# Reordering VectorE's side work in an attention layer, with the output bias moved from GpSimd to VectorE

**Profiler page.** How to read it: one execution, slowest core, us unless ns; L and a number is a source line. 1 busy time by engine, 2 the same in 40 slices (tenths; PEclk the granted TensorE clock), 3 DMA queues, 4 the chain that set the end, 5 groups by cost and what they waited for, 6 DMA issues and landing times.

```text
span 315.7 us, 5331 instructions; the slowest of 8 cores (311.9 to 315.7 us)
## 1 busy us (share of the span) xinstructions
PE 288.7 (91%) x2051; PEld 87.3 (28%) x2051; DVE 166.6 (53%) x359; ACT 258.5 (82%) x292; POOL 25.3 (8%) x73
## 2 busy tenths in 40 slices
PE   8787779989999989999599899999999999999972
PEld 8553112212133311321112232212222122232641
DVE  6885767555534131479837762251059704652381
ACT  3587476989999998999679799999999999988321
POOL 6020002010000010132000000000000001000060
PEclk9998798999999999999889999999999999999998
DMA  4662215202035002210213100002000000000004
GB/s 108 150 183 71 74 45 140 79 0 83 2 68 151 2 0 84 54 32 3 84 34 91 43 2 0 2 0 86 1 0 2 0 2 0 2 0 2 0 0 141
DMA packets 15702, 14.39 MB, mean 46 GB/s; under 512 B 2020, under 2 KB 15664, under 8 KB 15672
## 3 DMA queue, kind: packets, MB, share of 16 engines
q1 hardware_dynamic: 15256, 13.73, 15.9%
q10 hardware_dynamic: 416, 0.26, 0.3%
HBM read 9.70 MB, written 4.19 MB: 44 GB/s over the span
## 4 chain that ended last, share of the span: by engine, by line
PE 73%; ACT 10%; DVE 5%; issue 5%; DMA 4%; POOL 1%; SPq 0%; DVEq 0%; ACTq 0%
PE banks L1346 34%; PE banks L1322 18%; ACT probs L1218 9%; PE banks L1382 6%; PE banks L1396 4%; PE banks L1418 2%; DMA w_qkv<-in_w_qkv_t 2%; DMA xin<-in_x 2%; PE banks L1411 2%; PE banks L1373 1%; PE banks L1424 1%; PE banks L1525 1%; PE banks L1478 1%; PE banks L1249 1%; PE banks L1484 1%
## 5 line engine op out<-in xcount | busy, mean ns | idle before, releaser
L1218 ACT ACTIVATE probs<-banks 128x1024 f32<-128x1024 f32 x256 | 242.7, 1040 | 28.9 <-PE banks L1322 26.4
L1346 PE MATMUL banks<-probs,vs 128*32 128x512 f32 x1024 | 138.1, 614 | 6.6 <-DVE probs L886 4.5
L1322 PE MATMUL banks<-qs,ks 49*128 49x512 f16 x512 | 81.6, 388 | 1.8 <-DVE ks L803 0.3
L1346 PEld LDWEIGHTS banks<-probs,vs 128*32 128x32 f32 x1024 | 20.7, 108 | 60.3 <-ACT probs L1218 34.5
L1322 PEld LDWEIGHTS banks<-qs,ks 49*128 49x128 f16 x512 | 16.2, 94 | 66.2 <-ACT probs L1218 39.3
L831 DVE TENSOR_SCALAR qk_f<-banks,bias_qk 128x512 f32<-128x512 f32 x10 | 7.5, 751 | 35.0 <-PE banks L1382 34.9
L1382 PE MATMUL banks<-xt,ws 128*128 128x512 f16 x60 | 19.4, 418 | 6.0 <-issue 4.2
L886 DVE TENSOR_TENSOR probs<-probs,allowed 128x576 f32<-128x576 f32 (+2 forms) x36 | 23.4, 678 | 0.5 <-ACT probs L1218 0.2
L847 DVE SCALAR_TENSOR_TENSOR vs<-banks,bias_v 128x128 f32<-128x128 f32 x32 | 7.1, 283 | 25.0 <-PE banks L1396 25.0
L1396 PEld LDWEIGHTS banks<-ws,xt 128*128 128x128 f16 x192 | 11.3, 100 | 20.3 <-issue 17.3
L1396 PE MATMUL banks<-ws,xt 128*128 128x128 f16 x192 | 15.3, 224 | 0.7 <-issue 0.7
(11 more groups left out here) (175 smaller groups left out, 204.5 us busy)
## 6 DMA issues: line engine op xcount, KB each, us to landing
ks<-k_parts SPq DMA_DIRECT2D x42, 64.0 KB, 2.4
xin<-in_x SPq DMA_DIRECT2D x5, 512.0 KB, 7.1
k_parts<-parts SPq DMA_DIRECT2D x8, 256.0 KB, 2.5
qs<-q_parts SPq DMA_DIRECT2D x18, 64.0 KB, 2.4
q_parts<-parts SPq DMA_DIRECT2D x4, 256.0 KB, 2.4
w_qkv<-in_w_qkv_t SPq DMA_DIRECT2D x3, 256.0 KB, 6.7
out<-xin SPq DMA_DIRECT2D x4, 128.0 KB, 2.5
out<-xin SPq DMA_DIRECT2D x1, 512.0 KB, 3.2
```

What stands on the lines that cost most here:

```text
L1218: act.activation(probs[:, u % RING, 2 * slot:2 * slot + 2].rearrange("p c q -> p (c q)"), score_banks(2 * u + slot).rearrange("p c q -> p ...
L1322: last = pe.matmul(score_banks(slot)[:, e], ks[rows, pair, kb * P:(kb + 1) * P], qs[rows, pair, qc * CHUNK:(qc + 1) * CHUNK], start=True, ...
L1346: last = pe.matmul(banks[32 * c:32 * c + 32, out_bank(g)], vs[:, kb, at:at + 2 * HD], probs[:, u % RING, c], start=begin, stop=end)
```

**Timings so far.**

- time, median of 3: 316.5 us (316.47 to 317.2)
- profiled execution: 317.53 us, its span 315.7 us (cores 311.9 to 315.7)
- TensorE matmul busy: 288.7 us, 91%
- ScalarE busy: 258.5 us, 82%; the exponentials of L1218 alone 242.7 us
- VectorE busy: 166.6 us, 53%
- GpSimd busy: 25.3 us, 8%
- idle of ScalarE ahead of L1218: 28.9 us, of which 26.4 us ended by the scores of L1322
- chain that ended last: PE 73%, ACT 10%, DVE 5%, issue 5%, DMA 4%

**Reference program.**

```python
x = input_embeddings                    # (4, 2048, 256) f32, 16 heads of 16
h = layernorm(x)
q, k, v = split(h @ in_proj_weight.T + in_proj_bias)
scores = (q / 4) @ k.T                  # per head
scores = where((j <= i) & (j >= i - 16), -inf, scores)   # a band of 17 keys is masked out
x = x + (softmax(scores) @ v) @ out_proj_weight.T + out_proj_bias
h = layernorm(x)
x = x + tanh(h @ weight @ aux_weight1 @ aux_weight2 + bias)
```

**Modification.** VectorE's order within a unit becomes: finished output bank, masks, spare banks, division step. A mask is taken two units before its weighing where the lag is four or three, and one unit before where it is two. Chunk 1 of x is transposed beside unit 1 and no longer beside unit 2, two warming matmuls there go away, and its high halves are all written before its low halves, so that the projection may begin on the high ones. The ranges of the first two projections are reduced at unit 5 and no longer behind projection 2. The output bias is added to x by VectorE in four pieces, at units 43, 44, 66 and 67, where GpSimd added it in two. In the tail, transpose 2 is issued ahead of projection 1, transpose 3 and the test's transpose ahead of projection 2, and VectorE finishes the range test before it normalises tile 3.

```diff
@@ -99,7 +99,7 @@
 GUARD_AFTER = QK_ORDER.index((K, 0, 1))
 QK_FIRST = 2
 WARM_UP = 22
-WARM_AFTER, WARM_BEFORE_SCORES, WARM_BESIDE = 4, 4, {0: 4, 1: 2}
+WARM_AFTER, WARM_BEFORE_SCORES, WARM_BESIDE = 4, 4, {0: 4}
 
 
 SQUARE = 32
@@ -111,8 +111,8 @@
 BEFORE = -1
 SPARE_WORK = (
     (("v", 0, 0), (BEFORE,) * 8),
-    (("turn", 1, 0), (2,) * 4),
-    (("turn", 1, 1), (2,) * 4),
+    (("turn", 1, 0), (1,) * 4),
+    (("turn", 1, 1), (1,) * 4),
     (("qk", 2), (3,) * 6),
     (("qk", 3), (5, 5, 5, 6, 6, 6)),
     (("v", 1, 0), (8, 8, 8, 9, 9, 9, 10, 10)),
@@ -160,6 +160,9 @@
 RSQRT_BEHIND = {1: 2, 3: 3}
 WRITE_GUARD_AT = 55
 SPLIT_REST_AT = 7
+FIRST_RANGES_AT = 5
+RANGE_ORDER = [QK_FIRST, 0, 1, *range(QK_FIRST + 1, len(QK_ORDER))]
+ADD_BIAS_AT = {43: (0, 0), 44: (0, 1), 66: (1, 0), 67: (1, 1)}
 F_STATS_AT, F_NORMALISE_AT, TAIL_JOIN_AT, WORST_AT = 114, 116, 118, 123
 BIAS_SPLIT_AT = 98
 
@@ -186,6 +189,11 @@
 
 def weighed_at(u):
     return u + lag(u)
+
+
+def masked_at(u):
+
+    return weighed_at(u) - 2 if lag(u) > 2 else weighed_at(u) - 1
 
 
 def segment_of(u):
@@ -507,6 +515,7 @@
 
         spare_filled = sem("spare_filled")
         spare_emptied = sem("spare_emptied")
+        turn_high = sem("turn_high")
 
         context_done = sem("context_done")
         biased = sem("biased")
@@ -646,13 +655,6 @@
 
                 pool.wait_ge(products_ready, hg + 1)
                 pool.tensor_tensor(bound[:], product_max[:], half_power[:], ALU.pow).then_inc(bound_ready, 1)
-
-            def add_bias(c):
-
-                pool.wait_ge(x2_in[c], 16)
-                pool.wait_ge(bias_in, 2 * 16)
-                pool.tensor_tensor(x2[c], x2[c], keep["bias_o"][:].unsqueeze(1).to_broadcast([P, TPC, EMB]), ALU.add
-                                   ).then_inc(biased, 1)
 
             pool.memset(warm, 1.0).then_inc(warm_ready, 1)
             pool.memset(keep["minus_half"][:], -0.5).then_inc(consts, 1)
@@ -691,9 +693,6 @@
                     rsqrt(RSQRT_BEHIND[n])
                 if n == guard_numbers[1]:
                     bound_of(1)
-                if n == guard_numbers[1] + 1:
-                    for c in range(QCHUNKS):
-                        add_bias(c)
             pool.wait_ge(f_stats_done, 1)
             finished(pool.tensor_tensor(f_var_eps[:], f_mean_var[:, :, 1], keep["eps"][:], ALU.add))
             pool.tensor_tensor(f_rstd[:], f_var_eps[:], keep["minus_half"][:], ALU.pow).then_inc(f_rstd_done, 1)
@@ -774,6 +773,14 @@
 
                 dve.tensor_reduce(largest[:, n:n + 1], qk_f[:, n % QK_BUFFERS], AX.X, ALU.max,
                                   apply_absolute_value=True).then_inc(ranged, 1)
+
+            def add_bias(c, pair):
+
+                dve.wait_ge(x2_in[c], 16)
+                dve.wait_ge(bias_in, 2 * 16)
+                tiles = x2[c][:, 2 * pair:2 * pair + 2]
+                dve.tensor_tensor(tiles, tiles, keep["bias_o"][:].unsqueeze(1).to_broadcast([P, 2, EMB]), ALU.add
+                                  ).then_inc(biased, 1)
 
             def multiply_maxima(hg):
 
@@ -819,13 +826,24 @@
                         dve.tensor_copy(f_xt[:, :, tokens], both).then_inc(spare_emptied, 1)
                     else:
                         high, low = (xt[:, work[1], part, :, tokens] for part in (HIGH, LOW))
-                        settled(dve.tensor_scalar(high, both, SCALE_UP, None, ALU.mult))
+                        dve.tensor_scalar(high, both, SCALE_UP, None, ALU.mult).then_inc(turn_high, 1)
+                        if work == ("turn", 1, 0):
+
+                            return
+                        if work == ("turn", 1, 1):
+                            dve.wait_ge(turn_high, 1)
+                            dve.scalar_tensor_tensor(
+                                out=xt[:, 1, LOW, :, 0:2 * P], in0=banks[:, SPARE_BANK[number - 1]].rearrange("p (k i) -> p k i", k=HALVES),
+                                scalar=SCALE_UP, in1=xt[:, 1, HIGH, :, 0:2 * P], op0=ALU.mult, op1=ALU.subtract
+                            ).then_inc(spare_emptied, 1)
+                        dve.wait_ge(turn_high, 2 * work[1] + pair - 1)
                         dve.scalar_tensor_tensor(out=low, in0=both, scalar=SCALE_UP, in1=high, op0=ALU.mult,
                                                  op1=ALU.subtract).then_inc(spare_emptied, 1)
                 elif kind == "qk":
                     n = work[1]
                     which, c, hg = QK_ORDER[n]
-                    dve.wait_ge(ranged, n - QK_BUFFERS + 1)
+                    if n >= QK_BUFFERS:
+                        dve.wait_ge(ranged, RANGE_ORDER.index(n - QK_BUFFERS) + 1)
                     if n - QK_BUFFERS in guard_numbers:
                         dve.wait_ge(squared, 2 + guard_numbers.index(n - QK_BUFFERS) + 1)
                     dve.tensor_scalar(qk_f[:, n % QK_BUFFERS], bank, SCALE_DOWN * (HD ** -0.5 if which == Q else 1.0),
@@ -834,9 +852,6 @@
                     dve.wait_ge(qk_copied, n + 1)
                     dve.sem_inc(spare_emptied, 1)
                     split(n)
-                    if n == QK_FIRST:
-                        for first in range(QK_FIRST):
-                            take_range(first)
                     take_range(n)
                 elif kind == "v":
                     c, hg = work[1:]
@@ -860,7 +875,7 @@
                     c, hg, pair = work[1:]
                     tiles = x2[c][:, 2 * pair:2 * pair + 2]
                     if hg == 0 and pair == 0:
-                        dve.wait_ge(biased, c + 1)
+                        dve.wait_ge(biased, 2 * c + 2)
                     dve.tensor_tensor(tiles, tiles, tiles_of(bank), ALU.add).then_inc(spare_emptied, 1)
                 elif kind == "ffn":
                     pair = work[1]
@@ -1009,17 +1024,22 @@
                 for g in range(len(SEGMENTS) - 1):
                     if switch(g + 1) == u:
                         evacuate(g)
+                for v in range(UNITS):
+                    if masked_at(v) == u and MASKS[v + 1] > MASKS[v]:
+                        mask(v)
                 for work, at in SPARE_WORK:
                     if at[-1] == u - 1 > BEFORE:
                         take_spare(work)
                 for p, g in enumerate(PASS_SEGMENT):
                     scale_pass(p, u - switch(g + 1))
-                for v in range(UNITS):
-                    if weighed_at(v) - 1 == u and MASKS[v + 1] > MASKS[v]:
-                        mask(v)
+                if u == FIRST_RANGES_AT:
+                    for n in range(QK_FIRST):
+                        take_range(n)
                 if u == SPLIT_REST_AT:
                     for n, columns in enumerate(REST_COLUMNS):
                         split_weights(2 + n, columns)
+                if u in ADD_BIAS_AT:
+                    add_bias(*ADD_BIAS_AT[u])
                 if u == WRITE_GUARD_AT:
                     shift_of(1)
                     write_guard(1)
@@ -1129,10 +1149,10 @@
             tail_normalise(2)
             dve.wait_ge(tail_checked, 1)
             settled(dve.tensor_reduce(worst[:, 2:3], tail_fine[:], AX.X, ALU.min))
-            tail_normalise(3)
-
             settled(dve.tensor_scalar(bad[:], worst[:], -1.0, 1.0, ALU.mult, ALU.add))
             dve.tensor_reduce(any_bad_here[:], bad[:], AX.X, ALU.max).then_inc(checked, 1)
+            tail_normalise(3)
+
             tail_sum(0)
             dve.wait_ge(all_bad, 1)
             settled(dve.tensor_reduce(any_bad[:], all_of_bad, AX.X, ALU.max))
@@ -1377,6 +1397,8 @@
                     if i == 0 and hg:
                         pe.wait_ge(w_low, 4)
                     if i == 0 and c:
+                        pe.wait_ge(turn_high, 2 * c)
+                    if i == pieces - HALVES and c:
                         pe.wait_ge(spare_emptied, emptied_after("turn", c, 1))
                     w_part, x_part = PRODUCTS[half]
                     last = pe.matmul(bank, ws[:, w_part, k, weight_columns(which, hg)], xt[:, c, x_part, k],
@@ -1533,12 +1555,12 @@
             tail_out(3)
             tail_project(0)
             tail_turn(1)
+            tail_turn(2)
             tail_project(1)
-            tail_turn(2)
-            tail_project(2)
             tail_turn(3)
             pe.wait_ge(checked, 1)
             pe.transpose(all_of_bad, any_bad_here[:], ident[:]).then_inc(all_bad, 1)
+            tail_project(2)
             tail_project(3)
 
     return Part(fast_sync, fast_pool, fast_vector, fast_scalar, fast_tensor)
```

**Forecast.** TensorE and ScalarE were taken as both nearly full, so stalls were summed: 2.5 + 0.5 + 4 + 3.5 + 0.7 = 11.2 us, less 0.7 us, is 10.5 us, giving 306.0 us, range 302.5 to 310.5.

**After the run.** Faster: a run takes 3.7% less time than it did.

The changed kernel takes 305.06 us (304.35 to 305.34), the kernel before 316.49 us on the same chip: a ratio of 0.963 with a 95% interval of 0.9604 to 0.9656, or 11.4 us less. The forecast was 306.0 us in a range of 302.5 to 310.5.

The account below looks back on a forecast made before the run.

Parts of the forecast that it names:

- Bias: Stretched VectorE scaling beside GpSimd's 4.70 us bias, then ScalarE idles: moved to VectorE's free turns, 3.5 us back.
- Later masks: Weighings other than unit 1's wait 4.5 us for masks, three times; 4 us of that should go.
- Early units: Unit 1's weighing and ScalarE wait behind late masks: masks first and ranges moved give 2.5 us, earlier transposes 0.5 us.
- the transposes: Chunk 1, earlier: removes a TensorE wait, but unit 4's scores also need guard rows, so only 0.5 us counted.
- Tail: Transposes, copy and projection in series per tile; one tile ahead saves 0.7 us, net of tile 3's later normalisation.
- The deduction of 0.7 us for new waits: Taken off the 11.2 us sum, since some stalls overlap with ScalarE's own work or open new waits.
- The other side, 318.5 us: Bias additions and earlier masks block VectorE where it was free; row DMAs fix early units as before; slower: chance 0.03.

**Why the forecast of 306.0 us held, and which of its steps missed.**

The main cause is that VectorE came late with work that two nearly full engines waited for. With the masks alone put back behind the spare banks the kernel took 310.99 us, and with the bias alone put back on GpSimd 309.72 us, against 305.06 us with the whole change and 316.49 us before it. The transposes of chunk 1 and the tail, put back one at a time, gave 307.82 and 306.84 us. The four costs add up to 15.1 us, more than the 11.4 us of the change, for two reasons. The parts remove some of the same early stalls. And the units up to the tenth scatter: three kernels with the same code there took 22.3, 23.2 and 23.9 us for them in the median core, and the changed kernel's was the lowest. From unit 10 to the last exponential the cores of the changed kernel agree within 0.02 us in each stretch that I took, and the two main parts can be read there: the masks are worth 2.9 us and the bias 3.8 us.

- *Bias, forecast 3.5 us; right in mechanism and near in size.* The chain was read from the trace before: GpSimd busy 4.70 us, a VectorE scaling stretched from 0.49 to 3.47 us beside it, an output bank emptied late, ScalarE idle 2.90 and 1.67 us. Put back on GpSimd, the chain returned link by link, and units 56 to 62 took 4.57 us longer, just the sum of the two idles. But "should cost nothing" was wrong: in the changed kernel an addition on VectorE stands ahead of an output bank, TensorE waits 0.59 us for it, and the additions cost 0.73 us in all. That leaves 3.84 us. The run as a whole cost 4.7 us, and the rest isn't the bias's: it lies mostly in the unedited early units, where its slowest core waited 4.11 us for guard rows. The Trainium skill ("SBUF — State Buffer", section "Who interferes with whom") says that the only contention is over a pair of ports shared by VectorE and GpSimd, held as an exclusive lock. By that rule the scaling waits rather than runs slowly, and the trace agrees: it ends at 144.70 us, 0.29 us after GpSimd's last bias instruction. It needs 0.49 us by itself, so it must have begun a little before the recorded end of GpSimd's; such ends are rough in the profile.
- *Later masks, forecast 4 us; oversized.* The wait row gave 4.5 us in three waits, and I called them all other than the early one. One of the three (1.50 us) was at 45.5 us, within the early units. With the masks put back, the stretches from unit 10 to 56 and from 62 to 96 lost 1.80 and 1.82 us, 3.6 us together for some 3.0 us of waits. And behind unit 96 the new order itself costs 0.70 us, which leaves 2.9 us.
- *Early units, forecast 2.5 us for masks and ranges and 0.5 us for the transposes; the step that missed.* Up to unit 10 the mean core took 27.6 us before, and 23.4 us over the three kernels with the new early code: 4.2 us, not 3.0. The mis-sized term is the transposes: done alone in the kernel before they brought 2.0 us in time and 2.7 us in the mean core up to unit 10, and put back in the changed one they cost 2.8 and 1.9 us. Masks and ranges, put back together, cost 1.8 us up to unit 10 where 2.5 were forecast. I had held that the scores of unit 4 wait for the guard rows (rows that a small transfer adds to the query tile) at about the old start anyway. They didn't: before the change only two of eight cores waited for those rows at all, 0.5 and 0.7 us, since the projection ahead of unit 4 ended later than they landed. It ended late because TensorE first waited 1.75 us for the low halves and then, on six of the eight cores, took 1.85 to 2.72 us for six matmuls that take 1.47 us without the wait. The wait was counted for next to nothing, and the slower matmuls not at all.
- *Where a part of that went.* Now seven of eight cores wait for the guard rows, 1.4 to 3.1 us, and the eighth waits 1.6 us for key rows. So the earlier projection was turned in part into a wait for transfers, and these scatter. Core 0 waited longest, 3.1 us, and set the end at 302.5 us while the median core took 300.2. The median span fell by 13.7 us in the profiled executions, and the measured time, which goes by the slowest core, by 11.4 us.
- *Tail, forecast 0.7 us; right.* The chain from the last exponential to the last sum fell from 17.39 to 16.80 us on every core, by 0.59 us. Not forecast were 0.9 us behind the last sum (5.2 to 4.3 us). Both are back with the old tail order. But with only the masks put back, and the new tail in place, the end also took 5.4 us, so the order of the tail isn't all that sets it. What does was not tried.
- *The deduction of 0.7 us for new waits* was right in kind: the wait for the guard rows, the 0.7 us behind unit 96 and the 0.7 us of the additions are such waits. They are more than 0.7 us together. That the total came out within 1 us is in part luck: undersized transposes and the unforecast 0.9 us at the end made up for oversized masks and undersized new waits.
- *The other side, 318.5 us, came in one place only.* It was that earlier masks make VectorE wait for unfinished exponentials where it was free. VectorE does so now, 24.5 us in all, and TensorE no longer waits for a mask. But about unit 118 a mask waits 1.07 us for ScalarE, the copy of a spare bank waits behind it, and TensorE stands 0.64 us for the copy. That is the 0.70 us: the stretch from unit 96 to the last exponential took 64.03 us in the median core of the kernels with the early masks, and 63.33 us in those with the late.

**What to carry to other kernels.**

When two engines are both nearly full, look for short work of a third engine that stands in program order behind long work nobody is waiting for, and move what has a waiter to the front; its share of busy time, 53% here, says nothing about this. Look for operations whose duration differs between places in one trace: 0.49 against 3.47 us for one form pointed at GpSimd and from there to a stall 14 us later. Before calling an earlier start worthless because a transfer gates it, check in the trace whether anyone waited for that transfer, and price a wait of TensorE with the slower matmuls that can come behind it. Then look for what the new order itself delays: here moving every mask forward was worth 3.6 us in two places and cost 0.7 us in a third, where it may pay to leave one spare bank ahead of its mask; that was not tried.

**What I had not expected of the hardware.**

- The scaling began at 141.23 us, while the first of GpSimd's two bias instructions was running (139.71 us onwards, 4.70 us for both), and was done only behind the second. With the bias put back it did so again: GpSimd ended at 139.64 us, the scaling, begun at 136.46, at 139.92. So back-to-back GpSimd instructions held this operation off as one. The shuffles beside them were hardly slowed, 0.79 us against 0.75. In the tail before the change even an operation of 128x5 elements took 1.77 us beside GpSimd's last addition, and 0.17 us after the change, where it came ahead of that addition.
- A stall of TensorE can cost more than its length: 3.24 us of idle with the bias put back made units 56 to 62 take 4.57 us longer. Around the one with the bias put back the granted clock averaged 0.79 over 8 us, against 1.00 in the stretch before, where TensorE was 99% busy. Eight weighing matmuls took 1.90 us behind it and 1.06 us elsewhere; between the two levels, 1.2 and 2.4 GHz, the mean says that part of the stretch ran at the lower.
- Identical early code reached unit 10 at 22.3 us in one kernel's median core and 23.9 us in another's, and single cores needed 21.3 to 27.3 us; in them the scores of unit 4 waited up to 4.1 us for the guard rows. From unit 10 on the cores of the changed kernel agreed within 0.02 us in each stretch. Stretches inside the kernel, one core at a time, separated the parts better than the end of the slowest core, and showed two costs of 0.7 us that the end hides.
